# Moving sixteen weight-quantization tiles of a fused attention and FP4 feed-forward kernel from two early stages into the attention stage

**Profile.** How to read it: one execution, slowest core, us unless ns; L and a number is a source line. 1 busy time by engine, 2 the same in 40 slices (tenths; PEclk the granted TensorE clock), 3 DMA queues, 4 the chain that set the end, 5 groups by cost and what they waited for, 6 DMA issues and landing times. The chain is left out here.

```text
span 3883.9 us, 36158 instructions; the slowest of 8 cores (3867.0 to 3883.9 us)
## 1 busy us (share of the span) xinstructions
PE 2558.1 (66%) x9848; PEld 955.0 (25%) x9848; DVE 2459.0 (63%) x3881; ACT 1244.2 (32%) x1963; POOL 106.1 (3%) x199
## 2 busy tenths in 40 slices
PE   1111329315979899897979798894965575655656
PEld 1111214001222222222222222221423232223323
DVE  8888850474775858585866658524228858278585
ACT  1111203004555555555555555550002212022121
POOL 0000000000000000000000000000000000000000
PEclk9999999556979899897979798895887787777877
DMA  1111321000000101010100001006340020910302
GB/s 33 33 33 33 96 52 22 0 25 16 31 31 29 37 20 39 22 37 23 36 28 28 29 23 38 19 7 103 129 129 1 6 82 1 151 25 0 87 1 76
DMA packets 126529, 156.29 MB, mean 40 GB/s; under 512 B 77824, under 2 KB 88320, under 8 KB 124288
## 3 DMA queue, kind: packets, MB, share of 16 engines
q1 hardware_dynamic: 41056, 110.25, 9.2%
q10 hardware_dynamic: 69312, 17.31, 3.4%
q0 software_dynamic: 15968, 26.42, 2.8%
HBM read 98.89 MB, written 46.66 MB: 37 GB/s over the span
## 5 line engine op out<-in xcount | busy, mean ns | idle before, releaser
L764 ACT ACTIVATE pbuf<-psA,negB_col 128x512 bf16<-128x512 f32 x512 | 352.1, 688 | 345.8 <-PE psA L750 345.8
L764 ACT ACTIVATE pbuf<-psB,negB_col 128x512 bf16<-128x512 f32 x512 | 351.4, 686 | 283.7 <-PE psB L750 282.8
L780 PE MATMUL psD<-pbuf,V_h 128*128 128x512 bf16 x1024 | 304.5, 379 | 27.5 <-ACT pbuf L764 27.5
L780 PE MATMUL psC<-pbuf,V_h 128*128 128x512 bf16 x1024 | 307.8, 382 | 18.0 <-ACT pbuf L764 18.0
L750 PE MATMUL psA<-qT_all,kT_h 128*128 128x512 bf16 x1024 | 313.5, 388 | 0.4 <-DVEq L722 0.4
L750 PE MATMUL psB<-qT_all,kT_h 128*128 128x512 bf16 x1024 | 313.4, 388 | 0.0
L212 DVE TENSOR_REDUCE pbm<-wbuf 128x32 f32<-128x512 f32 (+1 forms) x136 | 91.2, 670 | 338.3 <-DMA WdqN<-wqout 137.8
L1015 PE MATMUL psC<-hqT_b,wdq_b 128*128 128x512 bf16 x704 | 171.8, 409 | 41.1 <-DVE obuf L1028 37.8
L780 PE MATMUL psE<-pbuf,V_h 128*1 128x512 bf16 x512 | 194.7, 380 | 0.0
L780 PE MATMUL psF<-pbuf,V_h 128*1 128x512 bf16 x512 | 193.0, 377 | 0.0
L342 PE MATMUL psA<-ident_t,xq_f 128*128 128x128 f32 x64 | 17.4, 426 | 241.1 <-DVE xq_f L254 241.1
(11 more groups left out here) (216 smaller groups left out, 4651.4 us busy)
## 6 DMA issues: line engine op xcount, KB each, us to landing
xbuf<-x_tok SPq DMA_DIRECT2D x16, 1024.0 KB, 5.4
rbuf<-resid_scr SPq DMA_DIRECT2D x32, 512.0 KB, 5.8
wbuf<-Wg SPq DMA_DIRECT2D x44, 256.0 KB, 2.7
wbuf<-Wu SPq DMA_DIRECT2D x44, 256.0 KB, 2.7
wbuf<-Wd SPq DMA_DIRECT2D x40, 256.0 KB, 2.7
xt_buf<-xT_own SPq DMA_DIRECT2D x8, 1024.0 KB, 6.9
resid_scr<-rstage SPq DMA_DIRECT2D x8, 1024.0 KB, 4.8
resid_scr<-obuf SPq DMA_DIRECT2D x16, 512.0 KB, 5.8
```

The source lines that it names most:

```text
L764: eb.em('scalar', lambda e, cglob=cglob, pb=pb: e.activation(out=pbuf[:, cglob % 2, :], in_=pb[:, :], func=AF.Exp, bias=negB_col[:], scale ...
L780: ins = (lambda e, kc=kc, cg=cg, lo=lo, hi=hi, dstp=dstp, dsl=dsl: e.matmul(dstp[dsl, 0:512], V_h[:, kc, lo:hi], pbuf[:, cg % 2, :], start ...
```

**Timings so far.**

| what | before |
|---|---|
| time, median of 2 runs | 3892.37 us (3878.71 to 3906.03) |
| the profiled execution's own time | 3885.48 us |
| its span, slowest core | 3883.9 us |
| spans of the 8 cores | 3867.0 to 3883.9 us |
| TensorE (PE) busy | 2558.1 us (66%) |
| VectorE (DVE) busy | 2459.0 us (63%) |
| ScalarE (ACT) busy | 1244.2 us (32%) |
| granted TensorE clock, mean of the cores | 0.846 to 0.849 |

**Computes.**

```python
def fp4_quant_dequant(x):             # blocks of 16 along the last dim
    xb = x.reshape(shape[:-1] + (shape[-1] // 16, 16))
    scale = jnp.maximum(jnp.max(jnp.abs(xb), -1, keepdims=True) / 6.0, 1e-12)
    idx = jnp.searchsorted(_MID, jnp.abs(xb / scale))
    return (_GRID[idx] * jnp.sign(xb / scale) * scale).reshape(shape)

def fp4_linear(x, w):
    return einsum('bsk,nk->bsn', fp4_quant_dequant(x), fp4_quant_dequant(w))

xn = layernorm(x)                     # x: (4, 4096, 1024)
# attention: 8 heads of 256, K and V from a latent of rank 64
q = xn @ Wq.T;  lat = xn @ Wkv_down.T
k = lat @ Wk_up.T;  v = lat @ Wv_up.T
attn = softmax(q k^T / 16) v @ Wo.T
# feed-forward: w_gate, w_up (2816, 1024), w_down (1024, 2816)
ffn = fp4_linear(silu(fp4_linear(xn, w_gate)) * fp4_linear(xn, w_up), w_down)
out = x + attn + ffn
```

**Modification.** No tile is quantized in the first and the second stage any more. In the third stage the tiles start from number 0; the first eight query blocks (heads 0 and 1) get five tiles each and the other twenty-four get four each, which is 136 in all.

```diff
     if B1_WQ:
-        emit_wq_units(eb, range(0, 8), PL1)
+        pass
...
-    emit_wq_units(eb, range(8, 16), PL2)
     barrier(eb, 'b23')
...
-    wq_next = 16
+    wq_next = 0
...
             qglob += 1
-            emit_wq_units(eb, range(wq_next, wq_next + 4), PL3)
-            wq_next = min(wq_next + 4, NW_UNITS)
+            kq = 5 if qglob <= 8 else 4
+            emit_wq_units(eb, range(wq_next, wq_next + kq), PL3)
+            wq_next = min(wq_next + kq, NW_UNITS)
```

**After the run.** Run time went down by 2.4%.

| what | before | after |
|---|---|---|
| median of all timed runs | 3896.15 us (10 runs) | 3797.37 us (11 runs) |
| ratio, 95% interval | 1 | 0.9761 (0.9719 to 0.9802) |
| the profiled execution's own time | 3885.48 us | 3797.37 us |
| its span, slowest core | 3883.9 us | 3795.7 us |
| TensorE / VectorE / ScalarE busy | 2558.1 / 2459.0 / 1244.2 us | 2556.1 / 2458.9 / 1242.9 us |

The medians include some runs in which the cores of one die ran at a lower clock; the ratio leaves those out. The kernel became 2.4% faster (by the interval, 2.0 to 2.8%), and the busy times changed by 2.0 us at most: the same work stands elsewhere. The two spans differ by 88.2 us.

The account below looks back on a forecast made before the run. VectorE working alone bounds two stretches before barriers; TensorE and ScalarE set attention's pace. 152 us won less 50 us at head boundaries and 17 us at the end gives 85 us: 3806 us predicted, from 3775 to 3842 us.

Parts of the forecast that it names:

- 67 us lost: In attention: 50 us at two head boundaries and 17 us before the third barrier, taken from the 152 us won.
- The two lone stretches: Before the first and second barriers VectorE quantizes eight tiles alone, 76 and 77 us; removing both counts as 152 us.
- the tail of the layernorm stage: Tail of the normalisation that shows once the lone stretches go; 76 and 77 us then count as 152 us.
- Five tiles don't fit a query block: Attention: a block lasts 42.8 us, a tile 9.77 us; four fit (39 us), five (49 us) do not.
- 25 us are lost at each of two boundaries: Next head's key maxima stand behind VectorE's last tile, out 50 us after the head's end; 25 us lost per boundary.
- the slack: At a head's start, before the change, VectorE's key maxima catch up with TensorE at 1139.70 us, leaving some 4 us.
- a delay to the third tile: A tile's store sits behind its block's row-sum store, so the third tile can start only when the block has ended.
- The last head loses 17 us before its barrier: The last head gets two tiles at its end, one of half width: about 17 us before the third barrier.
- The clock could take the gain back: TensorE at half speed for a further query block after each new stall, 43 us more, twice: about 3893 us.

**Why the prediction was right.**

The forecast was 3806 us, from 3775 to 3842 us; the median is 3797 us and the ratio 0.9761 (0.9719 to 0.9802). That the kernel became faster is clear; whether by over 2%, to which the forecast gave 0.62, the interval leaves just open. The main cause of the gain: VectorE no longer quantizes weights alone for two stretches that every other engine had to sit out, worth 82.5 us and 82.0 us by the marks of the two traces, and 73 us of that are given back inside attention (52.8 us at two head boundaries, 20.2 us at its end). With the eight tiles of the first stage put back (and four behind every query block) attention began 80.3 us later than in the changed kernel, and the kernel took 3821.80 us. (A tile is 128 rows of a weight, quantized on VectorE and stored through GpSimd's queue; a head of attention is a preparation, in which VectorE takes the maxima of the key norms, and four query blocks, each with a row-sum store in GpSimd's queue ahead of its tiles' stores.)

The forecast's sum was 152 us won less 67 us lost, 85 us; the marks show 164 less 73, 91 us. Both were too small, by 12 and by 6 us, and in the sum these two errors partly cancel, which is luck. (3892 less 85 us is 3807 us and not 3806, which changes nothing.)

Point by point:

- *The two lone stretches are worth 152 us.* The mechanism was right, the size too small: they were worth 164 us. The windows that were read (470 to 546 and 812 to 889 us) cut off part of each stretch. Eight tiles of 9.77 us are 78.2 us, not 76, and the step to the next stage was longer behind tiles: at the second stretch the next stage began 3.9 us after the end of VectorE's last tile (888.74 to 892.64 us), and without tiles 0.5 us after the end of its last operation (730.39 to 730.91 us). At the first one TensorE's first matmul came 8.4 us after the issue of the load that it waits for, and 4.8 us after it without tiles (549.34 to 557.70 and 473.80 to 478.63 us); why wasn't tried. The prediction took 1 us off for the tail of the layernorm stage; no such loss shows.
- *Five tiles don't fit a query block, so VectorE ends about 50 us after the head and 25 us are lost at each of two boundaries.* Right in size: 25.8 and 27.0 us, TensorE waiting 27.48 us for VectorE's key maximum where it waits 1.93 us otherwise, and the last tile stored at 1002.22 us, 51.6 us after the head's row sums were copied (950.64 us). That is 28.3 us later than before (23.3 us), so the slack, put at 4 us, was some 3 us. The first half of the reason was only part of it: five tiles are longer than a block, but that alone makes no stall. With the same twenty tiles per head, and only the tile stores put ahead of the row-sum store in GpSimd's queue, the last tile was out 22.4 us after the row sums, the heads went back to 216 us, and the kernel took 3725.32 us (0.9591 of before). Twenty tiles of 9.77 us are 195 us, and a head has 215 us. What is missing is the time that VectorE stands idle in each head's first block (it was busy 18.0 of 46 us there, and 42.0 of 46 us with the exchange): the two output buffers are full, the first store stands behind the row-sum store, and that one waits for the block's end. The prediction named that store, but as a delay to the third tile, not as the reason why five don't fit. The idle time could be read before the change: VectorE waited 28.27 us for a tile's store in the first block of head 0 there (until 986.98 us).
- *The stall needs the fifth tile.* With four tiles behind every block, VectorE idled as long (27.62 us) in the first block of head 1, and the heads took 215 us. The eight tiles that were then left at the end cost 75 us, and the kernel took 3816.17 us (0.9848). Idle time and the fifth tile make the stall together; in the runs that had only one of them a head took 215.3 to 216.5 us, at most 1.3 us more than before.
- *The last head loses 17 us before its barrier.* It lost 20.2 us (from the last row-sum store to the next stage's first load 7.6 us before, 27.8 us after), for the third and fourth tile of the last block. With the tile stores ahead of the row-sum store it was 8.3 us.
- *The clock could take the gain back, if the stalls left TensorE at half speed for a further block each.* They didn't. TensorE's granted clock was 0.51 and 0.50 in the stalled preparation of head 1, as in the preparations before the change (0.50 and 0.51), and the block after it had 0.94 where it had 0.96 before (windows of 47 and 46 us): its row sums came 46.3 us after the exponent's bound was ready (1018.09 to 1064.37), against 45.3 us before (1153.93 to 1199.21).

The Trainium skill (TensorE: Matmul & The Clock Gate, in the section on the 32x32 sub-arrays) says that VectorE's queue is strictly first in, first out, and that GpSimd's is so for each of its Q7 cores. The traces agree, on GpSimd for the transfers that it issues: the first key maximum of head 1 starts at 1001.58 us, when the last tile is through, though the matmul that makes its input ran at 961.59 us; and a tile's store goes out right behind the row-sum store of its block (1064.37 and 1064.91 us). The Trainium skill (DMA: Bandwidth & Descriptors, in the anatomy of one DMA issued by GpSimd) puts about 2.0 us of fixed time on a transfer, to which 128 KB at the rate given there add an estimated 0.3 us. The tile stores here landed 2.4 us after issue (median), so an idle time of 28 us comes from the place in the queue, not from the transfer.

**What to carry to other kernels.**

Work that is moved behind a busy engine is hidden only if everything that it stands in line with is on time too: check, per engine, what the moved instructions' stores and loads stand behind, and what of the old work now stands behind them. Count the room by the unit at whose end somebody waits for the engine (here a head of 215 us, not a block of 42.8 us), and take off the time in which a full buffer keeps the engine idle. A row with a long idle time ended by a store's landing, on an engine that "has room", is the sign; here the row-sum store and its block's tile stores changing places in one queue was worth some 70 us (3797.37 to 3725.32 us). That exchange was not run with the kernel before.

**What the runs showed that was not expected.**

- Behind a tile store the next stage began late: GpSimd issued the last store of the second stage at 889.30 us, for 0.54 us, and then stood idle for 2.80 us until its first instruction behind the barrier (892.64 us); behind the first stage's last store it was 2.74 us. At the barrier that ends attention the same idle time was 7.1 to 8.4 us in the five traces, with a row-sum store or a tile store in front, so 3 us is no general price. Which part of the barrier takes it wasn't tried.
- The code from the output-weight load to the end is the same in all five kernels, and took 1247.6 us (the first stage's tiles put back) to 1258.3 us (before) in the profiled executions. So a difference of some 10 us between the totals of two profiles may come from stretches that the edit doesn't touch; the marks around the edited stretch leave these out.
